# Projections from high x alone, with a full high U and a doubled low triangle

### What is the reference?

```
z_l, z_g, v = x @ W_lang.T, x @ W_grav.T, x @ W_V.T          # per graph, 128 x 512
A_l = max(zn @ zn.T, 0) * (1 - eye)                          # zn: rows of z_l over their norm
d2  = max(sq + sq.T - 2 * z_g @ z_g.T, 0)                    # sq: row sums of z_g * z_g
A_g = exp(-d2 / (2 sigma^2)) * (1 - eye)
K   = w_l * rownorm(A_l * adj) + (1 - w_l) * rownorm(A_g * adj)
x1  = layernorm(x + (K @ v) @ W_O.T)
out = layernorm(x1 + (adj * adj) @ x1 + bias)                # the second layer, with its weights from adj
```

### What does the change do?

- The high part of U is stored as all sixteen blocks of a kind (`u_hi`); the blocks below the diagonal are transposed copies, made in the setup by twelve TensorE transposes and six ScalarE copies. The low part (`u_lo`) keeps its ten blocks; GpSimd doubles those off the diagonal. Diagonal blocks are halved in both, now by one instruction for a row.
- A projection takes high ht alone: four products with `u_hi` and c+1 with `u_lo` for chunk c, in place of 3(c+1).
- Low ht is stored doubled: GpSimd makes it, ScalarE doubles it in place. It is used in the scores and in the values, which take a halved copy of high W_V W_O with it.
- A projection waits for high ht only; all four chunks of a group are split by ScalarE in the last step of the group before. GpSimd makes the low parts in three steps of four, ahead of the degree floors.
- Raw transposed x has one buffer of four chunks, loaded chunk by chunk, and raw x four rows of a graph each, loaded graph by graph. Working tiles share memory with raw weights.

```diff
-        u_w = sb("u_w", [P, 2, 2, BLOCKS, P], F32R)
-        vo_w = sb("vo_w", [P, 2, C, D], F32R)
-
-        xt = sb("xt", [P, 2, C, GROUP * P])
-        xn = sb("xn", [P, 2, GROUP, D])
+        u_hi = sb("u_hi", [P, 2, C, C, P], F32R)
+        u_lo = sb("u_lo", [P, 2, BLOCKS, P], F32R)
+        vo_w = sb("vo_w", [P, 3, C, D], F32R)
+
+        xt = sb("xt", [P, C, GROUP * P])
+        xn = sb("xn", [P, GROUP, D])
...
+        def low_half(m):
+
+            ahead = {3: (5, 6), 0: (6,), 1: (6,)}.get(m % C, ())
+            return [m + q for q in ahead if 2 * C <= m + q < B]
+
+        def twice(m):
+
+            return low_half(m - 1) if m >= C else [C + m]
...
         PASSES = ((0, 0), (0, 1), (1, 0))
+        VALUE_PASSES = ((0, 0), (0, 1), (1, 2))
...
+            def turn_blocks():
+
+                pe.wait_ge(ident_set, 3)
+                pe.wait_ge(prod_lo, 2 * C)
+                for n, (ps, c, at) in zip(turned_kind, turned_home):
+                    for d in range(c):
+                        pe.transpose(ps[:, at + d * P:at + (d + 1) * P], u_hi[:, n, d, c, :].bitcast(F32),
+                                     ident[:, :]).then_inc(u_turned, 1)
...
+                        if (n, e, a, b) == (2, 2, 0, 0):
+                            turn_blocks()
...
             def project(m, k, ps):
 
-                kind, c, _ = unit(m, k)
+                kind, c = unit(m, k)
+                for d in range(C):
+                    if m % C == 0 and k == 0:
+                        pe.wait_ge(ht_hi, m + d + 1)
+                    pe.matmul(ps[:, :], u_hi[:, kind, d, c, :], ht[:, 0, (m // C) % 2, d, :, :],
+                              start=(d == 0), stop=False)
                 for d in range(c + 1):
-                    for a, b in PASSES:
-                        mm = pe.matmul(ps[:, :], u_w[:, a, kind, row_at[d] + c - d, :],
-                                       ht[:, b, (m // C) % 2, d, :, :],
-                                       start=(d == 0 and (a, b) == PASSES[0]),
-                                       stop=(d == c and (a, b) == PASSES[-1]))
+                    mm = pe.matmul(ps[:, :], u_lo[:, kind, row_at[d] + c - d, :], ht[:, 0, (m // C) % 2, d, :, :],
+                                   start=False, stop=(d == c))
                 mm.then_inc(hu_mm[k], 1)
...
-            pe.wait_ge(prod_lo, 2 * C)
+            pe.wait_ge(lo_doubled, 2 * (C - 1))
+            pe.wait_ge(u_full, len(turned_home))
...
             pe.wait_ge(prod_lo, 3 * C)
+            pe.wait_ge(vo_halved, C)
             values(0).then_inc(v_mm, 1)
...
             def project_ahead(m, k):
-                pe.wait_ge(ht_lo, unit(m + C, k)[2])
                 pe.wait_ge(hu_lo[k], m + 4)
                 project(m + C, k, hu_ps[k])
...
+            def double_lo(m):
+                _, (_, lo) = raw_chunk(m)
+                act.wait_ge(ht_lo, m + 1)
+                act.activation(lo, lo.bitcast(F32), ACT.Copy, scale=2.0).then_inc(ht_two, 1)
...
                 if m >= 4:
                     y_out(m - 4)
-                if m % C == 0 and m + 7 < B:
-                    split_ht(m + 7)
+                for q in twice(m):
+                    double_lo(q)
                 split_next(m, 0)
                 hu_high(m, 1)
                 if m >= 1:
...
                 split_next(m, 1)
                 distance_exp(m)
                 split_next(m, 2)
+                split_next(m, 3)
...
             for m in range(END):
-                if m % C == 1 and m + 6 < B:
-                    pool.wait_ge(ht_hi, m + 7)
-                    split_ht(m + 6)
                 norms(m)
                 if m >= 2:
                     deviations(m)
-                split_next(m, 0)
-                split_next(m, 1)
+                for q in low_half(m):
+                    split_ht(q)
                 floors(m)
-                split_next(m, 2)
                 coefs(m)
```

More of the change, by code:

```diff
@@ L81, in build @@
         w1 = sb("w1", [P, 2, P], F32R)
-        p_sb = sb("p_sb", [P, 2, 2 * P])
+        work = sb("work", [P, C, D])
+        p_sb = work[:, 0].rearrange("p (a n) -> p a n", a=2)
+        edges = work[:, 1].rearrange("p (a b n) -> p a b n", a=2, b=2)
+        res1, x1f = work[:, 2], work[:, 3]
+        rows = sb("rows", [P, C, D])
+        res2, y = rows[:, 0:2], rows[:, 2:4]
         p_down = sb("p_down", [P, P])
@@ L88, in build @@
         gauss = sb("gauss", [P, P])
-        edges = sb("edges", [P, 2, 2, P])
         kmix = sb("kmix", [P, P])
         kmat = sb("kmat", [P, P])
[L92 to L95, removed]
         half_sq = sb("half_sq", [P, 2])
@@ L131, in build @@
         adj_in, small_in = sem("adj_in"), sem("small_in")
-        xt_in = [sem("xt_in0"), sem("xt_in1")]
-        xn_in = [sem("xn_in0"), sem("xn_in1")]
+        xt_in = [sem(f"xt_in{c}") for c in range(C)]
+        xn_in = [sem(f"xn_in{b}") for b in range(GROUP)]
         y_free = [sem("y_free0"), sem("y_free1")]
@@ L140, in build @@
         prod_hi, prod_lo = sem("prod_hi"), sem("prod_lo")
+        lo_doubled, u_turned, u_full, vo_halved = sem("lo_doubled"), sem("u_turned"), sem("u_full"), sem("vo_halved")
+        ht_two = sem("ht_two")
         gate_exp, gate_ops = sem("gate_exp"), sem("gate_ops")
@@ L160, in build @@
         var_set, rstd_set, shift_set, y_set = sem("var_set"), sem("rstd_set"), sem("shift_set"), sem("y_set")
-        xn_groups = x_d.rearrange("(g b) n d -> g n b d", b=GROUP)
-        w_raw = [xt[:, 0], xt[:, 1], xn[:, 0], xn[:, 1]]
+        w_raw = [xt[:, :], work[:, :], xn[:, :], rows[:, :]]
         w_dram = [wlang_d, wgrav_d, wv_d, wot_d]
@@ L185, in product_row @@
             width = (C - d) * P
-            parts = [u_w[:, part, n, row_at[d]:row_at[d] + C - d, :].rearrange("p k n -> p (k n)")
-                     for part in range(2)]
+            parts = [u.rearrange("p k n -> p (k n)")
+                     for u in (u_hi[:, n, d, d:C, :], u_lo[:, n, row_at[d]:row_at[d] + C - d, :])]
             return banks[d][:, 0:width], parts, width
@@ L192, in raw_chunk @@
             g, c = (m // C) % 2, m % C
-            return xt[:, g, c, :], [ht[:, part, g, c, :, :].rearrange("p b n -> p (b n)") for part in range(2)]
+            return xt[:, c, :], [ht[:, part, g, c, :, :].rearrange("p b n -> p (b n)") for part in range(2)]
         UNITS = [((0, 1), (0, 2)), ((1, 1), (1, 2)), ((0, 0), (0, 3)), ((1, 0), (1, 3))]
         def unit(m, k):
-            kind, c = UNITS[m % C][k]
-            return kind, c, m - m % C + c + 1
+            return UNITS[m % C][k]
         early_banks = [*hu_ps, setup_ps]
@@ L210, in hu_out @@
         def hu_out(part, m, k):
-            kind, c, _ = unit(m, k)
+            kind, c = unit(m, k)
             return hu[:, part, (m // C) % 2, c, :, kind, :]
-        def ht_early(m, c):
-            return m + 5 + c if m % C == 3 and m + 5 < B else None
+        turned_home = [(v_ps, 1, 0), (v_ps, 3, P), (hu_ps[0], 2, 0), (hu_ps[0], 2, 2 * P), (hu_ps[1], 3, 0), (hu_ps[1], 1, 3 * P)]
+        turned_kind = [0, 0, 0, 1, 1, 1]
+        def low_half(m):
[3 more added lines that the diff above has]
+            return low_half(m - 1) if m >= C else [C + m]
         def by_graph(ap):
@@ L224, in build @@
         PASSES = ((0, 0), (0, 1), (1, 0))
+        VALUE_PASSES = ((0, 0), (0, 1), (1, 2))
         END = B - GROUP
-        spare_f32 = xt[:, 0].rearrange("p c n -> p (c n)")
+        spare_f32 = xt[:, :].rearrange("p c n -> p (c n)")
         end_p = [spare_f32[:, k * 2 * P:(k + 1) * 2 * P] for k in range(2)]
@@ L259, in _, with load_chunk, load_rows @@
             sp.dma_start(bias[:, :], bias_d.partition_broadcast(P)).then_inc(small_in, 16)
[L260 to L270, removed]
-            def load_ahead(m):
[L273 to L282, removed]
+            def load_chunk(q):
+                group, c = q // C, q % C
+                if group == 0:
+                    sp.wait_ge(w_lo, C)
+                else:
+                    sp.wait_ge(ht_lo, q - C + 1)
+                sp.dma_start(xt[:, c, :], xt_d[group][:, c, :]).then_inc(xt_in[c], 16)
+            def load_rows(g):
+                if g < GROUP:
+                    sp.wait_ge(w_lo, 3 * C)
+                else:
+                    sp.wait_ge(res1_set, g - GROUP + 1)
+                sp.dma_start(xn[:, g % GROUP, :], x_d[g]).then_inc(xn_in[g % GROUP], 16)
+            for q in range(2 * C):
+                load_chunk(q)
+            for g in range(GROUP):
+                load_rows(g)
+            for q in range(2 * C, 3 * C):
+                load_chunk(q)
+            def load_ahead(m):
+                if m >= 1:
+                    for q in low_half(m - 1):
+                        if q + C < B:
+                            load_chunk(q + C)
+                if 2 <= m < B - 2:
+                    load_rows(m + 2)
             for m in range(B + 4):
@@ L318, in project @@
             def project(m, k, ps):
-                kind, c, _ = unit(m, k)
```

(67 more changed lines are left out.)

### What does the profiler show before the change?

How to read it: one execution, slowest core, us unless ns; L and a number is a source line. 1 busy time by engine, 2 the same in 40 slices (tenths; PEclk the granted TensorE clock), 3 DMA queues, 4 the chain that set the end, 5 groups by cost and what they waited for, 6 DMA issues and landing times.

```text
span 1257.8 us, 21014 instructions
## 1 busy us (share of the span) xinstructions
PE 1240.5 (99%) x6422; PEld 1054.0 (84%) x6422; DVE 1062.6 (84%) x2979; ACT 638.2 (51%) x1322; POOL 720.5 (57%) x1564
## 2 busy tenths in 40 slices
PE   9999999999999999999999999999999999999995
PEld 8888888888888888888888888888888888888883
DVE  5478889888889888889888888888888888888886
ACT  5445545555545555545555545555545555445543
POOL 3155566655556665556665556665556665556656
PEclk9999999999999999999999999999999999999997
DMA  8102222212222212222212222202222212221101
GB/s 303 43 10 92 101 92 95 83 42 93 101 92 98 84 39 92 101 92 102 83 39 90 101 93 101 89 32 91 100 93 101 91 32 93 97 93 68 59 26 59
DMA packets 42783, 106.53 MB, mean 85 GB/s; under 512 B 3504, under 2 KB 3632, under 8 KB 38576
## 3 DMA queue, kind: packets, MB, share of 16 engines
q1 hardware_dynamic: 42672, 105.20, 24.1%
HBM read 71.63 MB, written 33.55 MB: 84 GB/s over the span
## 4 chain that ended last, share of the span: by engine, by line
PE 96%; POOL 2%; issue 1%; DVE 1%; ACT 0%; POOLq 0%
PE hu_ps L323 35%; PE v_ps L333 27%; PE s_ps L374 14%; PE kv_ps L363 7%; PE l_ps L390 7%; PE s_ps L354 2%; PE s_ps L401 1%; PE s_ps L406 1%; PE s_ps L312 1%; PE kv_ps L312 1%; PE l_ps L312 0%; POOL rstd L968 0%; PE setup_ps L323 0%; POOL x L975 0%; PE hu_ps L312 0%
## 5 line engine op out<-in xcount | busy, mean ns | idle before, releaser
L323 PE MATMUL hu_ps<-ht,u_w 128*128 128x512 f32 x1902 | 474.5, 391 | 0.0
L323 PEld LDWEIGHTS hu_ps<-ht,u_w 128*128 128x128 f32 x1902 | 349.2, 188 | 66.0
L333 PE MATMUL v_ps<-vo_w,ht 128*128 128x512 f32 x1512 | 378.2, 399 | 0.0
L333 PEld LDWEIGHTS v_ps<-vo_w,ht 128*128 128x128 f32 x1512 | 274.7, 188 | 53.6
L537 ACT ACTIVATE hu<-hu_ps 128x512 fp32r<-128x512 f32 x248 | 148.7, 599 | 163.2 <-PE hu_ps L323 159.4
L374 PEld LDWEIGHTS s_ps<-hu,ht 128*128 128x128 f32 x1512 | 198.0, 191 | 9.8
L374 PE MATMUL s_ps<-hu,ht 128*128 128x256 f32 x1512 | 201.0, 283 | 0.0
L887 POOL TENSOR_TENSOR ht<-xt,ht 128x512 fp32r<-128x512 f32 x128 | 184.5, 1453 | 5.6 <-ACT ht L489 5.6
L635 DVE TENSOR_TENSOR hu<-hu_ps,hu 128x512 fp32r<-128x512 f32 x254 | 170.1, 670 | 3.8 <-ACT hu L515 3.4
L527 ACT ACTIVATE p_sb<-s_ps 128x256 f32<-128x256 f32 x125 | 48.1, 385 | 236.1 <-PE s_ps L374 236.1
L922 POOL TENSOR_SCALAR var_eps<-moments 128x2 f32<-128x2 f32 (+1 forms) x122 | 28.3, 232 | 243.1 <-DVE moments L727 243.1
(11 more groups left out here) (156 smaller groups left out, 1886.3 us busy)
## 6 DMA issues: line engine op xcount, KB each, us to landing
xt<-xt_dram SPq DMA_DIRECT2D x32, 1024.0 KB, 5.8
xn<-x_dram SPq DMA_DIRECT2D x32, 1024.0 KB, 5.4
out_dram<-y SPq DMA_DIRECT2D x128, 256.0 KB, 2.1
xt<-w_lang_dram SPq DMA_DIRECT2D x4, 256.0 KB, 3.3
xt<-w_grav_dram SPq DMA_DIRECT2D x1, 1024.0 KB, 7.3
xn<-w_v_dram SPq DMA_DIRECT2D x1, 1024.0 KB, 9.5
xn<-w_ot_dram SPq DMA_DIRECT2D x1, 1024.0 KB, 11.8
bias<-bias_dram SPq DMA_DIRECT2D x1, 256.0 KB, 10.4
```

What stands on the lines that cost most here:

```text
L323: mm = pe.matmul(ps[:, :], u_w[:, a, kind, row_at[d] + c - d, :], ht[:, b, (m // C) % 2, d, :, :], start=(d == 0 and (a, b) == PASSES[0]), ...
L333: mm = pe.matmul(v_bank(m)[:, :], ht[:, a, (m // GROUP) % 2, c, m % GROUP, :], vo_w[:, b, c, :], start=(c == 0 and (a, b) == PASSES[0]), s ...
```

### How fast was the old version?

| | before |
|---|---|
| time, median of 3 runs | 1258.83 us |
| profiled execution: its time; span | 1259.53 us; 1257.8 us |
| TensorE matmul (PE) | 1240.5 us, 99%, 6422 instructions |
| TensorE weight load (PEld) | 1054.0 us, 84% |
| VectorE (DVE) | 1062.6 us, 84%, 2979 instructions |
| ScalarE (ACT) | 638.2 us, 51%, 1322 instructions |
| GpSimd (POOL) | 720.5 us, 57%, 1564 instructions |
| DMA | 106.53 MB, 85 GB/s on average |
| granted TensorE clock, mean | 0.994 of full speed |
| chain that ended last | PE 96%, of it projections 35%, values 27%, scores 14% |

### What was predicted before the run?

The prediction took TensorE to bound the steady part, so its instruction count sets the time. Removed products, transposes, setup waits and late coefficients summed as 1258.8 - 64 + 3 + 2 + 3 = 1203 us, range 1193 to 1220.

### What happened to the run time?

The kernel now needs 4.1% less time.

| | before | after |
|---|---|---|
| time, median | 1258.96 us (4 runs) | 1207.61 us (4 runs, 1206.95 to 1209.13) |
| ratio, 95% interval | | 0.9593 [0.9576, 0.9609] |
| span of the profiled execution | 1257.8 us | 1205.8 us |
| first score starts at | 48.45 us | 53.09 us |
| score of graph 124, the first of the last four, starts at | 1213.51 us | 1161.93 us |

The kernel is 4.1% faster. By spans 52.0 us are gone: the loop gives 56.2, the end 0.4, and the setup takes 4.6 back. The three stretches are cut at the starts of two score products on TensorE's timeline, which both kernels have.

The account below looks back on a forecast made before the run.

Parts of the forecast that it names:

- its main step: Steady loop: TensorE is busy 40.00 of 40 us, so the number of its instructions counts; 256 products fewer.
- The products removed save 64 us: Projections on TensorE: 256 products fewer over 32 groups, 64 us, all on the path; a step falls from 9.4 to 8.9 us.
- The price of 0.25 us: TensorE's cost of one product of 512 columns, taken as 358.4 us / 1434.
- GpSimd's splits ahead of the floors will cost some 3 us through late coefficients: Loop: low ht made before the degree floors makes VectorE wait for coefficients in more steps; 3 us reach TensorE.
- VectorE still fits: Loop: VectorE's work of 7.9 us a step, 8.3 in busier stretches, fits steps of 8.9 us; waits for kv shrink.
- The strongest way to a slower time, VectorE at 9.5 us a step through late coefficients: Loop: coefficients 0.67 us late every step plus GpSimd's splits make VectorE set the step, about 1271 us; chance of slower 0.04.
- The setup costs 3 us of transposes and 2 us of waits: Setup: twelve TensorE transposes at 0.27 us add 3 us; new doublings on GpSimd and ScalarE hold TensorE some 2 us.

### Why was the prediction right?

The forecast of 1203 us with 1193 to 1220 held the measured 1207.61 us, and its main step holds: TensorE has no time free, and the change takes 256 products from it. The main cause of the 51.4 us is this: each of 124 steps has two products fewer, and the step falls from 9.41 to 8.96 us, 56.2 us in the loop. The count of products alone gives 42.5 us of that; the rest needs the new order of GpSimd's splits with it. Point by point:

- *The products removed save 64 us.* The mechanism was right, the size was off. The price of 0.25 us was busy time over count; by starts a product costs 56.22 / 248 = 0.227 us, and 0.228 us where four stand in a row in the setup, so 256 of them are 58 us. That is the largest error of the sum, 6 us.
- *GpSimd's splits ahead of the floors will cost some 3 us through late coefficients.* This step failed, and in its sign. The old order did not keep the shorter step: with two products of each step left out of the kernel before and GpSimd's three splits in one round, every fourth step took about 9.4 us (two of them over 9.6), the loop 1122.6 us in place of 1108.8, and the kernel 1215.6 us. That the projections no longer needed low x changed nothing by itself (1216.0 us); with the new order as well it was 1201.6 us and the loop 1108.9 us. So 13.7 of the loop's 56.2 us hang on the spread of GpSimd's splits over three rounds; whether that would do with projections that still need low x was not tried. In the kernel before, whose steps are 9.41 us, the late round did not show: TensorE had no wait between 200 and 1100 us. VectorE's wait for the coefficients, which the forecast feared and which was 16 us in 900, is gone.
- *VectorE still fits.* Right: 37.02 us busy in 40, 8.3 us a step, TensorE with no wait. It loses 0.59 us a step at the normalization to GpSimd's splits and gains 0.37 at the diagonal of the scores, which they used to meet; its wait for kv, 0.67 us a step, falls to about 0.4.
- *The strongest way to a slower time, VectorE at 9.5 us a step through late coefficients*, did not come. What came nearest is the old order of splits with the shorter step: there GpSimd's work did hold up the step, one in four at about 9.4 us, but through the inverse norm, for which TensorE waited, and not through VectorE.
- *The setup costs 3 us of transposes and 2 us of waits.* The first score starts 4.6 us later; as the early projections have eight products fewer (8 x 0.227 = 1.8 us), about 6.5 us were added to the rest. Of them the transposes are 1.3, as they start 0.11 us apart and not 0.27, which was again busy time over count of short batches. The largest part was not foreseen: GpSimd's splits of the first x fall on VectorE's subtractions of the last weight, which take 1.49 us each on average in place of 0.68; TensorE waits 2.0 us for them and then runs some 3.4 us at a granted clock of 0.53, which costs 1.6 us more. With those splits held back until VectorE was done, the kernel took 1204.1 us. A further 1.1 us is a wait for the first eviction behind ScalarE's four doublings, and of the 2 us of waits that the forecast put on the doublings this alone came; with these moved as well the first score started at 48.33 us, as before the change, and the time was 1203.0 us. The four parts are 6.0 of the 6.5 us.

The terms by the measurements: 58.1 - 6.5 + 0.4 (the end) = 52.0 us, the difference of the spans.

That 1203 came so near is partly luck: the saving was put 6 us too high, and the loss at VectorE of 3 us, which did not come, made up for half of it.

### What carries over to other kernels?

Take the price of an instruction on a busy engine from the distance of starts, not from busy time over count. When the bound engine is relieved, ask of each other engine which of its rounds is the longest, not what its mean load is: a GpSimd busy 58% of the time held up TensorE in every fourth step because three splits fell into one round. And after moving work in a setup, look for the engine that shares something with it: here 4.6 us were given back in the first 50 us and could be had again by one wait and a change of order.

### What did the runs show of the hardware?

Three of VectorE's four subtractions of the last weight, with both inputs in SBUF, took 1.75 us each while GpSimd subtracted tiles in SBUF, and the fourth, after GpSimd's last one had ended, took 0.68 us; with GpSimd's first splits held back the four took 0.68 us on average. The Trainium skill says in "SBUF — State Buffer", section "Who interferes with whom", that a VectorE instruction with two SBUF inputs contends with a GpSimd instruction that reads SBUF, and that the port pair which the two share is an exclusive lock; the trace agrees. With the splits held it shows what that costs a short instruction: a product of 128 x 1 numbers, both inputs in SBUF, that met the first of the moved splits took 1.20 us in place of 0.14. There, VectorE's evictions of the low part of U, with one input in PSUM, ran among the same splits in the time that they have without them (0.68 us for 512 columns).

The clock fell after a short rest: in the kernel after, TensorE had been busy up to about 21.9 us, stood 2.0 us, and the granted clock from 23.9 to 27.3 us was 0.53 of full speed, near the lower level of 1.2 GHz. The products then started 0.42 us apart against 0.227 us at 2.4 GHz. The eight of them that began before 27.27 us took 3.41 us in place of 8 x 0.227 = 1.82, so the wait of 2.0 us cost 1.6 us more. With the splits held back and that wait gone, the granted clock was 1.00 from 20.5 to 25.5 us.
